# One transfer with 32 KB rows per expert for w2, in place of four with 8 KB rows

**Trace summary.** The page is one execution under the profiler, slowest core; times in us unless marked ns, Lnnn a source line. Parts: engine busy times, 40 slices in busy tenths (PEclk is TensorE's granted clock), DMA queues, the critical chain, the costliest instruction groups (busy, mean ns, idle before and its releaser), DMA issues.

```text
span 2128.4 us, 38516 instructions
## 1 busy us (share of the span) xinstructions
PE 1843.2 (87%) x13626; PEld 1307.8 (61%) x13626; DVE 1224.9 (58%) x2501; ACT 956.7 (45%) x3069; POOL 147.0 (7%) x196
## 2 busy tenths in 40 slices
PE   6999999999999999999999999968666667667654
PEld 5788888888888888888888888732111111111123
DVE  5788788788878888888878877641000000000025
ACT  3667666666667667666666666630000000000000
POOL 0010011010010010001001101100000000000000
PEclk9999999999999999999999999979888888888875
DMA  7466566565565656556655655779999999999999
GB/s 219 114 165 159 132 153 171 142 155 147 153 158 147 159 151 153 143 149 165 154 135 142 167 145 147 229 288 416 428 426 426 429 427 425 429 428 424 428 345 397
DMA packets 102488, 519.93 MB, mean 244 GB/s; under 512 B 23005, under 2 KB 23261, under 8 KB 78366
## 3 DMA queue, kind: packets, MB, share of 16 engines
q1 hardware_dynamic: 85772, 459.70, 66.1%
q0 software_dynamic: 11856, 40.38, 5.6%
q10 hardware_dynamic: 4698, 17.76, 2.1%
HBM read 344.99 MB, written 38.40 MB: 180 GB/s over the span
## 4 chain that ended last, share of the span: by engine, by line
PE 66%; DMA 22%; DVE 7%; issue 2%; ACT 1%; SPq 1%; POOL 0%; DVEq 0%; ACTq 0%
DMA ring<-L_ffn_w_in 21%; PE A L729 17%; PE A L738 15%; PE TP L778 9%; PE O L790 6%; PE S L768 5%; PE A L1082 5%; PE M L721 3%; DVE xr L1051 2%; PE M L748 1%; PE A L1085 1%; SPq L106 1%; DVE negmax L599 1%; PE M L833 1%; PE M L895 1%
## 5 line engine op out<-in xcount | busy, mean ns | idle before, releaser
L395 ACT ACTIVATE pr<-S,negmax 128x256 f32<-128x256 f32 x1024 | 477.0, 472 | 446.7 <-DVE negmax L599 438.4
L599 DVE TENSOR_REDUCE negmax<-S 128x2 f32<-128x512 f32 x512 | 351.0, 686 | 189.4 <-PE S L768 185.0
L778 PE MATMUL TP<-ident,pr 128*128 128x128 f32 x2048 | 308.1, 273 | 1.1 <-ACT pr L395 1.0
L1082 PE MATMUL A<-ring,hT 128*32 128x512 f32 x1024 | 182.1, 876 | 113.7 <-DMA ring<-L_ffn_w_in 110.5
L778 PEld LDWEIGHTS TP<-ident,pr 128*128 128x128 f32 x2048 | 237.5, 141 | 1.9 <-ACT pr L395 1.2
L729 PE MATMUL A<-xT,w_q 128*128 128x256 f32 x1536 | 218.1, 293 | 3.8 <-DVE w_q L689 3.8
L729 PE MATMUL A<-cT,w_k 128*128 128x256 f32 x1536 | 216.0, 291 | 4.3 <-DVE cT L544 3.0
L768 PE MATMUL S<-k_stack,q_stack 128*128 128x256 f32 x1024 | 211.7, 288 | 8.4 <-issue 3.3
L738 PE MATMUL A<-w_o,oT 128*128 128x512 f32 x768 | 210.4, 409 | 0.7 <-DVE oT L590 0.6
L738 PE MATMUL A<-w_v,cT 128*128 128x512 f32 x768 | 208.4, 407 | 0.0
L729 PEld LDWEIGHTS A<-xT,w_q 128*128 128x128 f32 x1536 | 194.8, 194 | 16.5 <-issue 12.4
(11 more groups left out here) (137 smaller groups left out, 2089.3 us busy)
## 6 DMA issues: line engine op xcount, KB each, us to landing
ring<-L_ffn_w_in SPq DMA_DIRECT2D x136, 1024.0 KB, 27.2
ring<-L_ffn_w_in SPq DMA_DIRECT2D x30, 4096.0 KB, 34.6
q_stack<-qk SPq DMA_DIRECT2D x512, 128.0 KB, 2.3
k_stack<-qk SPq DMA_DIRECT2D x512, 128.0 KB, 2.4
xt<-x_in SPq DMA_DIRECT2D x32, 512.0 KB, 3.6
ct<-ctx_in SPq DMA_DIRECT2D x32, 512.0 KB, 3.8
x<-x_in POOLq DMA_DIRECT2D x32, 512.0 KB, 4.9
x_scratch<-x POOLq DMA_DIRECT2D x32, 512.0 KB, 3.2
```

Of the source, the lines that this page charges most:

```text
L395: last = nc.scalar.activation(pr[:, s % 2, q, :], S[s % 2][:, T * q:T * q + T], ACT.Exp, bias=negmax[:, s % 2, q:q + 1], accum_out=den[:, ...
L599: nc.vector.reduce_max(negmax[:, s % 2, :], S[s % 2][:, :].rearrange("p (q t) -> p q t", q=TT), axis=AX.X, negate=True).then_inc(maxed, 1)
L778: last = turn(TP[hh % 2][:, T * kt + P * qt:T * kt + P * qt + P], pr[:, hh % 2, qt, P * kt:P * kt + P], ident[:])
L1082: last = mm(OP[n][B * c:B * c + B, :], hT[:, n, s, B * c:B * c + B], ring[:, PER * n + KC + c, D * s:D * s + D], start=(s == 0), stop=(s = ...
```

**Starting point.**

| what | value |
|---|---|
| time, median of 3 runs | 2128.03 us (2124.01 to 2131.38) |
| the profiled execution: its time / its span | 2130.24 us / 2128.4 us |
| granted TensorE clock, mean over the span | 0.928 |
| TensorE matmul busy | 1843.2 us (87%) |
| VectorE busy / ScalarE busy | 1224.9 us (58%) / 956.7 us (45%) |
| HBM read / written | 344.99 MB / 38.40 MB |
| chain that ended last: PE / DMA / DVE | 66% / 22% / 7% |
| of it `DMA ring<-L_ffn_w_in` | 21% |
| loads of 1 MB into the ring: count, issue to landing | 136, 27.2 us |
| loads of 4 MB into the ring: count, issue to landing | 30, 34.6 us |

**Computes.**

```python
B, T, D, E, HID, K = 32, 256, 512, 32, 2048, 8
x = x + tanh(g_xattn) * attention(layernorm(x), ctx_1024)
probs = softmax(layernorm(x) @ gate_w.T + gate_b, axis=-2)
vals, idx = top_k(probs over the 256 tokens, 8)
merged = einsum('bked,bke->bed', tok, vals)                    # 32 x 32 x 512
h = gelu(einsum('bei,eih->beh', [merged, 1], w1))              # w1: 32 x 513 x 2048
o = einsum('bej,ejo->beo', [h, 1], w2)                         # w2: 32 x 2049 x 512
out = x + tanh(g_ffn) * scatter_add(idx, o * vals)
```

**Patch.** The host reorders `w2` so that its DRAM layout is expert, partition, chunk, 4 x 512; the bias row becomes an input of its own, `b2`. In the loop the four loads of an expert's `w2` become one of 4 MB, with one row of 32 KB for each partition. The loads ahead of the loop (experts 0 and 1) remain 1 MB each, with rows of 8 KB, now 32 KB apart. What lands in SBUF, and where, is the same, and TensorE's instructions are the same but for three waits fewer per expert in the loop.

```diff
+    def load_w2(self, sp, w2, e, n):
+
+        sp.dma_start(self.ring[:, PER * n + KC:PER * n + PER, :], w2[e]).then_inc(self.piece_in[PER * n + KC], 16)
+
-    def load_biases(self, eng, w1, w2):
+    def load_biases(self, eng, w1, b2):
 
         eng.dma_start(self.biases[0:E, 0, 0:HID], w1[:, D, :]).then_inc(self.bias_in, 16)
-        eng.dma_start(self.biases[0:E, 0, HID:HID + D], w2[:, HID, :]).then_inc(self.bias_in, 16)
+        eng.dma_start(self.biases[0:E, 0, HID:HID + D], b2).then_inc(self.bias_in, 16)
...
         else:
-            c = i - KC
-            src = w2[e, D * c:D * c + D, :].rearrange("(p s) n -> p (s n)", p=P)
+            src = w2[e, :, i - KC, :]
         sp.dma_start(self.ring[:, slot, :], src).then_inc(self.piece_in[slot], 16)
...
             after(sp, h_mm, e - 1)
             sh.load_w1(sp, w1, e, n)
             after(sp, o_mm, e - 1)
-            for i in range(KC, PER):
-                sh.load_piece(sp, w1, w2, e, n, i)
+            sh.load_w2(sp, w2, e, n)
...
-                        dve.wait_ge(piece_in[b // 2], 16 * (2 if 0 < b // 2 % PER < KC else NP + 1))
+                        dve.wait_ge(piece_in[b // 2], 16 * (NP + 1 if b // 2 % KC == 0 else 2))
...
             for c in range(HC):
-                after(pe, piece_in[PER * n + KC + c], 16 * i + 16)
+                if c == 0 or isinstance(i, int):
+                    after(pe, piece_in[PER * n + KC + c], 16 * i + 16)
...
-    laid = {"L0_ffn_w1": given["L0_ffn_w1"], "L0_ffn_w2": given["L0_ffn_w2"], "L0_xattn_bo": given["L0_xattn_bo"]}
+    laid = {"L0_ffn_w1": given["L0_ffn_w1"], "L0_xattn_bo": given["L0_xattn_bo"]}
     laid["x"] = given["x"].reshape(B, TT, P, D).transpose(0, 2, 1, 3)
+    laid["L0_ffn_w2"] = given["L0_ffn_w2"][:, 0:HID].reshape(E, HC, P, KC * D).transpose(0, 2, 1, 3)
+    laid["b2"] = given["L0_ffn_w2"][:, HID]
```

More of the change, by code:

```diff
@@ L126, in tile, with attention_and_routing @@
         return self.nc.alloc_sbuf_tensor_at(name, shape, F32, offset=at)
-def attention_and_routing(nc, st, sh, w1, w2, x, ctx, wq, wk, wv, wo, bo, consts, x2_dram, merged_dram, picked_dram):
+def attention_and_routing(nc, st, sh, w1, w2, b2, x, ctx, wq, wk, wv, wo, bo, consts, x2_dram, merged_dram, picked_dram):
     sb = lambda name, shape, dt=F32: st.enter_context(nc.sbuf_tensor(name, shape, dt))
@@ L306, in _ @@
         sp.wait_ge(pv, 4 * B)
-        sh.load_biases(sp, w1, w2)
+        sh.load_biases(sp, w1, b2)
         sp.wait_ge(p_out, 16 * (NG - 1))
@@ L1116, in build @@
         sh = Shared(nc, st)
-        place = attention_and_routing(nc, st, sh, A["L0_ffn_w1"], A["L0_ffn_w2"], A["x"], A["ctx_1024"], A["L0_xattn_Wq"],
+        place = attention_and_routing(nc, st, sh, A["L0_ffn_w1"], A["L0_ffn_w2"], A["b2"], A["x"], A["ctx_1024"], A["L0_xattn_Wq"],
                               A["L0_xattn_Wk"], A["L0_xattn_Wv"], A["L0_xattn_Wo"], A["L0_xattn_bo"], A["consts"],
```

**After the run.** Change in run time: -0.43%.

The kernel after takes 2120.8 us (median of 12 runs, 2117.92 to 2125.05), beside 2131.36 us for the kernel before in 12 runs (2124.01 to 2134.5). The medians lie 10.6 us apart. The ratio, which uses all the runs and not the two medians, is 0.9957, 95% interval 0.9946 to 0.9968: 9.1 us less (6.8 to 11.5). The profiled execution took 2122.15 us, its span is 2120.4 us.

A forecast was written before the change was run, and what follows sets the result against it. The prediction took the transfer queue, with DMA engines always busy, to bound the expert loop. Saving 30 x 0.27 = 8 us from 2128 us gives 2120 us; it expected 2120.5 us, within 2115 to 2128.

The forecast's parts named there:

- the transfers bound the loop: Expert loop: 16 DMA engines busy throughout at 427 GB/s, TensorE 83.17 of 120 us; only a shorter transfer shortens it.
- the wait for four pieces or one ends at the same moment: TensorE's wait for w2 in the loop: the second product needs all four chunks anyway, so no gain.
- w2 was slower than w1 by some 0.45 us: Expert loop: w2 as four transfers with 8 KB rows costs some 0.45 us more than w1 as one.
- the store of an expert's output: In w2's stretch of the loop: the store takes 0.18 us of the engines' time per expert.
- the other 0.27 us: w2's loads in the loop: extra time per expert beyond the store, 0.27 us, which the change removes.
- the finer cut: w2's loads in the loop: 384 more row packets and 48 more packets under 512 B, costing 0.27 us.
- w2 becomes what w1 is: w2's load in the loop: with its extra packets removed, it becomes what w1's single transfer is.
- row packets and completion marks share the cost: w2's loads in the loop: 384 more row packets and 48 more marks together cost 0.27 us.
- The sum, 30 x 0.27 = 8 us: Whole loop: 30 experts loaded, 0.27 us saved on each, 8 us in all, all on the path.
- faster by over 0.3%: Whole kernel: a time below 2121.6 us, given chance 0.56.
- within 0.3%: Whole kernel: a time within 0.3% of the kernel before, given chance 0.39.
- The way to slower: Loop's landings: large transfers leave engines less even, 0.2 us per expert, 2134 us; slower by over 0.3% had chance 0.05.

The follow-up runs named there:

- the second measurement: The kernel after, unchanged, measured once more beside the kernel before: 2122.46 us, ratio 0.9978 (0.9968 to 0.9989).

**Why the prediction was right.**

The main cause of the measured outcome: in the expert loop the time is that of the weight transfers, and each row of a transfer (a partition's unbroken part of it in DRAM) costs an engine a fixed 9.2 ns on top of its bytes. Rows of 32 KB in place of 8 KB are 384 fewer for each expert's w2, 24 for each of the 16 engines, which is 0.22 us; over 30 experts this is 6.6 us. In the traces the stretch from the first expert's first product to the last expert's second product fell from 613.01 to 606.41 us (607.35 in a second trace). With rows of 4 KB, so 56 more for each engine than with 32 KB, an expert took 0.515 us more, the same 9.2 ns a row. The kernel took 9.1 us less in one measurement and 4.7 us less in another.

- **That the transfers bound the loop, and the wait for four pieces or one ends at the same moment.** Right. Busy DMA share 1.01 before and after, rate 427 and then 433 GB/s, while TensorE was busy 81 to 83 of 120 us; and TensorE's waits still end with a landing. With one transfer in place of four but rows of 8 KB, the time was that of before (ratio 1.0002), so waiting for the whole of w2 at once cost nothing, and fewer issues and waits gained nothing.
- **That w2 was slower than w1 by some 0.45 us, 0.18 us of it the store of an expert's output.** The gap was 0.44 us in the mean of 20 experts (10.12 and 9.68 us). The store's part was slightly oversized: with the store doubled an expert took 0.17 us more, and w2 0.15 us more.
- **That the change removes the other 0.27 us.** This is the term that was mis-sized: an expert lost 0.22 us. The prediction gave to the finer cut all that the store didn't explain; after the change w2 still takes 0.24 us more than w1, and some 0.07 to 0.09 us of that is neither the store nor the row size. So "w2 becomes what w1 is" was only nearly so.
- **That row packets and completion marks share the cost.** The marks are packets under 512 B that report a transfer as landed. The prediction put both in one term and didn't have to tell them apart. They are unequal: with one transfer in place of four and the rows left at 8 KB, which halved the marks (288 to 144 in 60 us), w2 stayed at 10.12 us; with rows of 4 KB in one transfer it rose to 10.41 us. The rows are all of it that shows, the marks none. The Trainium skill's page "DMA: Bandwidth & Descriptors", section "Anatomy of one DMA", which is on transfers issued by GpSimd, calls the semaphore write itself essentially free; the trace, with transfers issued by SyncE, agrees, with those 10.12 us.
- **The sum, 30 x 0.27 = 8 us.** In the loop it was 30 x 0.22 = 6.6 us. That the forecast of 2120.5 us came out at 2120.8 us is luck. The kernel before, taken at 2128 us for the forecast, measured 2131.36 us beside it, and the kernel after 2122.46 us in the second measurement, which is on the other side of the forecast's border of 2121.6 us between "faster by over 0.3%" and "within 0.3%". The end of the attention part alone moved by up to 7 us among the traced kernels (1421.89 to 1428.77 us), though none of them changed its computation, and by 3.2 us between two traces of the same kernel.
- **The way to slower (uneven engines behind large transfers, 2134 us).** Not seen: w1, right behind a transfer of 32 KB rows, took 9.67 us after and 9.68 us before. Whether any of w2's unexplained 0.07 to 0.09 us is of this kind, no run tells.

**What to carry to other kernels.**

Where the DMA engines are busy all the time, compare like transfers by the distance between their landings, with a mean over many. Two streams of equal bytes and unequal rows give an upper bound of what the rows cost, not the cost itself: of the 0.44 us between w2 and w1 only 0.22 us was the rows. Then count rows per engine, not transfers: lengthening rows from 8 to 32 KB gave 2% of w2's time, joining four transfers with the same rows gave nothing. A difference of 0.3% of the whole needs the trace as well as the measured time; here two sets of 12 runs gave 9.1 and 4.7 us, and the loop's own 0.22 us an expert was the same in both traces.

**What the hardware showed that was not expected.**

- **Transfers of 32 partitions nearly halve the rate, and that of their neighbours too.** With w2 cut by partitions into four transfers of 32 each, rows of 32 KB kept, the loop moved 221 GB/s in a stretch of 100 us, and 235 GB/s over 20 experts, in place of 427 to 433 GB/s, with the engines shown busy all the time, and w1, untouched with 128 partitions, took 16.99 us in the mean of 20 experts (10.36 to 21.51) in place of 9.7. The kernel took 2607.5 us in its fastest run, where the kernel before took 2126.68 us. The Trainium skill's page "SBUF — State Buffer", section "Door 1: The DMA port swizzle", has 32 adjoining partitions reach 8 of the 16 ports; about half the rate agrees with that. No run here varied which partitions go together, so the cause is argued, not shown. Nor does the trace show why w1 slows as well; that it follows w2 in the same queue is one guess.
- **A busy share of 1.00 says nothing of the rate.** In that kernel it was 1.00 at 221 GB/s, and in the kernel before 1.01 at 427 GB/s.
- **The row's cost is that linear.** It is 9.2 ns for each, from 8 to 32 and from 8 to 64 row packets per engine in an expert's w2; whether the packet or the jump in DRAM costs it, no run tells apart. w1 after, 4.19 MB in 9.67 us, runs at 434 GB/s. The page "DMA: Bandwidth & Descriptors" of the Trainium skill, section "Where 436 GB/s comes from", puts the ceiling of the SBUF ports at 435 GB/s; the trace agrees, so little is left to win by the transfers' shape.
